# One reciprocal root, one operation less: the layer norm of an eight-core, two-layer transformer kernel

## The chip, the cores and the metric

The kernel runs on the eight cores of one Trainium2 chip. A core has five engines with queues of their own: TensorE (PE in the profile, its weight loads PEld), VectorE (DVE), ScalarE (ACT), GpSimd (POOL) and SyncE (SP), which here starts the DMAs. They meet only at semaphores. The metric is the time on the device, in microseconds, of the slowest core. All eight cores run one program on different data and exchange nothing while they run.

## The reference

Two post-norm transformer layers on x of 4 x 512 x 512 in float32. Layer 0 is a windowed attention with 32 query heads, 8 key and value heads and rotary positions; layer 1 is a causal attention with 32 heads of 16 and linear biases. Each attention and each feed-forward is added to its input and normalised. Cut to what matters:

```
def _layernorm(x, axis=-1, eps=1e-05):
    m = jnp.mean(x, axis=axis, keepdims=True)
    v = jnp.var(x, axis=axis, keepdims=True)
    return (x - m) / jnp.sqrt(v + eps)
...
x = _layernorm(x + _L0_attn_ref(x, ...), axis=-1)
x = _layernorm(x + _L0_ffn_ref(x, ...), axis=-1)
x = _layernorm(x + _L1_attn_ref(x, ...), axis=-1)
x = _layernorm(x + _L1_ffn_ref(x, ...), axis=-1)
```

The feed-forward is silu(x1) * x2 with x1, x2 the two halves of x w12 + b12, followed by w3 and b3.

## The kernel before

Each pair of cores has one batch of 512 tokens. In layer 0 both compute all 512 tokens, as four tiles of 128 tokens (`TT`); from layer 1's queries on, each core has only its own 256, as two tiles. Every product is made of three float32 matmuls (lines 573 to 575): high by high, low by high, high by low, where the high part is a cast to a shorter float32 (`fp32r`) and the low part the rest. So each activation and each weight is split: ScalarE casts the high part (line 1148), VectorE subtracts it for the low part (`low`, line 1479); weights are split by GpSimd, in pieces of 256 columns, one cast (line 438) and one subtraction (line 440) by turns, as soon as SyncE's DMA has put them in the stage buffer.

The order of the work on each engine is written out by hand, and every engine runs its list in order. The residual stream is `xn`. It is normalised eight times by tiles (`LN_TILES`): norms 0 and 1 are the first norm of layer 0 on tiles 0, 1 and 2, 3; norms 2 and 3 the second; norms 4 and 5 are the first norm of layer 1 on one tile each (`OWN_TILES` 0 and 2), norms 6 and 7 its second. A norm is, all on VectorE:

- `ln_stats`: `bn_stats` and `bn_aggr` for each tile (lines 1668, 1669), mean and variance in `meanvar`;
- `ln_rsqrt(ln, steps)`: step 0 makes a first guess y of the reciprocal root with integer operations (lines 1686 to 1688), for both tiles in one instruction each. Steps 1 to 3 are Newton steps on a column for each tile: z = y * y * half (line 1693), y = (z + 1.5) * y (line 1698). With two tiles the two columns go by turns, and each instruction waits only for its own column's last;
- `ln_apply`: xn = (xn - mean) * y for each tile (line 1705).

Norms 0, 1, 2, 3, 5 and 7 run whole (`layernorm`). Norm 4 is placed in pieces in quad 6 of layer 1's softmax: statistics, steps 0 and 1, two low parts of keys, steps 2 and 3, apply. Norm 6 is placed in pieces in the last feed-forward:

```
            ln_rsqrt(6, (0,))
            own_add(1, 0)
            ln_rsqrt(6, (1, 2))
            own_gate(1, 0)
            ln_rsqrt(6, (3,))
            own_add(1, 1)
            own_gated_low(1, 0)
            own_gate(1, 1)
            ln_apply(6)
```

After a norm TensorE transposes `xn` (line 636 for norms 0 to 3, line 1003 for norms 4 and 5), ScalarE and VectorE split the transposes, and the next projections follow. Before norm 0's and norm 5's transposes TensorE runs filler transposes of the identity (line 648; `LN_FILL` 24, `OWN_LN_FILL` 14). Norms 1 and 2 are followed on VectorE by gates of the feed-forward (lines 1717 to 1719: `ffn_gate`) and their low parts (`gated_low`). In norm 6's list `own_add` is line 1823, `own_gate` lines 1830 and 1831. Norm 6 and 7 are followed by the stores of the output (line 425).

Of the kernel before, what the change touches and what calls it, by code (L numbers as in the profile page):

```python
# [32 lines left out]
EPS = 1e-5  # L33
# [19 lines left out]
def build(nc, x, xT, weights, b12, b12_rows, battn, bias_rows, rope, mask0, rel, ident, headscale, out):  # L53
    f32, f32r, i32 = mybir.dt.float32, mybir.dt.float32r, mybir.dt.int32
    ALU, ACT = mybir.AluOpType, mybir.ActivationFunctionType
    ctx = ExitStack()
    with ctx:
        def sb(name, shape, dt=f32):
            return ctx.enter_context(nc.sbuf_tensor(name, shape, dt))

        def sem(name):
            return ctx.enter_context(nc.semaphore(name))
# [37 lines left out]
        meanvar = sb("meanvar", [P, 2, 2])  # L100
        newton = sb("newton", [P, 3, 2])
# [133 lines left out]
        c_dve = sem("vector_chain")  # L235
# [1230 lines left out]
        def _(dve):  # L1466
            count = [0]

            def link(ins):

                count[0] += 1
                ins.then_inc(c_dve, 1)
                dve.wait_ge(c_dve, count[0])
# [201 lines left out]
            def ln_slot(ln, i):  # L1675

                return OWN_TILES.index(LN_TILES[ln][i]) if len(LN_TILES[ln]) == 1 else i

            def ln_rsqrt(ln, steps):

                first = ln_slot(ln, 0)
                cols = slice(first, first + len(LN_TILES[ln]))
                half, y = newton[:, 0, cols], newton[:, 1, cols]
                for step in steps:
                    if step == 0:
                        link(nc.vector.tensor_scalar(half, meanvar[:, cols, 1], EPS, -0.5, ALU.add, ALU.mult))
                        link(nc.vector.tensor_scalar(y.bitcast(i32), half.bitcast(i32), 1, None, ALU.logical_shift_right))
                        link(nc.vector.tensor_scalar(y.bitcast(i32), y.bitcast(i32), -1.0, RSQRT_MAGIC, ALU.mult, ALU.add))
                        continue
                    for k in range(first, cols.stop):  # L1690
                        half_k, y_k, z_k = (newton[:, j, k:k + 1] for j in range(3))
                        dve.wait_ge(c_dve, count[0] - (cols.stop - first) + 1)
                        nc.vector.tensor_scalar(z_k, y_k, y_k, half_k, ALU.mult, ALU.mult).then_inc(c_dve, 1)  # L1693
                        count[0] += 1
                    for k in range(first, cols.stop):
                        half_k, y_k, z_k = (newton[:, j, k:k + 1] for j in range(3))
                        dve.wait_ge(c_dve, count[0] - (cols.stop - first) + 1)
                        nc.vector.tensor_scalar(y_k, z_k, 1.5, y_k, ALU.add, ALU.mult).then_inc(c_dve, 1)
                        count[0] += 1
                dve.wait_ge(c_dve, count[0])  # L1700

# [6 lines left out]
            def layernorm(ln):  # L1708
                ln_stats(ln)
                ln_rsqrt(ln, range(4))  # L1710
                ln_apply(ln)
# [192 lines left out]
            for n in range(QUADS):  # L1904
# [16 lines left out]
                if n == 0:  # L1921
                    l1_q_low(3)
                    l1_values(3)
                elif n == 2:
                    l1_k_low(0, 1)
                    l1_k_low(1, 1)
                elif n == 6:
                    ln_stats(4)
                    ln_rsqrt(4, (0, 1))
                    l1_k_low(2, 1)  # L1930
                    l1_k_low(3, 1)
                    ln_rsqrt(4, (2, 3))
                    ln_apply(4)
                elif n == 5:
                    l1_residual(0)
                elif n == 7:
                    own_xT_low(0)
                elif n in (8, 9):
                    own_add(0, n - 8)
# [126 lines left out]
```

## Time and profile before

| what | value |
|---|---|
| median of 3 runs | 515.38 us (515.29 to 515.74) |
| the profiled execution | 516.0 us |
| its span on the slowest core (core 5) | 514.2 us |
| spans of the eight cores | 509.5 to 514.2 us |
| PE busy | 487.9 us (95%) |
| DVE busy | 416.8 us (81%), 891 instructions |
| ACT busy | 297.7 us (58%) |
| POOL busy | 338.7 us (66%) |

The span runs from the first to the last instruction of a core; the time of an execution is a little longer. Busy shares are means over the whole: they do not tell who is waited for at a norm. The first norm starts near 350 us, so the eight norms lie in the last third of the span.

### The profile page before, as it was taken

Reading aid. Unit: us, or ns where it says so; the run is one execution under the profiler, and the core shown is the slowest. Engines: PE = TensorE matmul, PEld = TensorE weight load, DVE = VectorE, ACT = ScalarE, POOL = GpSimd, SP = SyncE. Lnnn points to the kernel's source line nnn. Section 1 sums busy time; section 2 is a strip of 40 time slices with the busy share of each in tenths; the row PEclk is TensorE's granted clock in tenths of the full one; section 3 lists DMA queues with packets and bytes.
Section 4 is the critical chain, followed back from the end, with each engine's and each line's share of the span. In section 5 each row is a group of like instructions: output and inputs, shape, how many; then the busy total and the mean of one; then the engine's idle time right before and its main releaser. Section 6 shows DMA issues by size and latency. Waiting matters only on the chain.

```text
span 514.2 us, 9669 instructions; the slowest of 8 cores (509.5 to 514.2 us)
## 1 busy us (share of the span) xinstructions
PE 487.9 (95%) x3298; PEld 419.1 (82%) x3298; DVE 416.8 (81%) x891; ACT 297.7 (58%) x813; POOL 338.7 (66%) x502
## 2 busy tenths in 40 slices
PE   8999899999999999999999999999999999989892
PEld 7877788888888988888888888878997977667671
DVE  2868989989989888987987987968969788875775
ACT  3467657657756766657666766650312477777500
POOL 0659989999798993991970990798945866145110
PEclk9999999999999999999999999999999999999998
DMA  7346132321313221221220121123041322001001
GB/s 143 119 117 217 45 108 77 103 83 64 100 63 103 83 70 53 83 78 47 83 77 6 54 70 42 41 83 122 24 122 64 103 83 85 0 3 43 1 1 41
DMA packets 13009, 37.36 MB, mean 73 GB/s; under 512 B 1824, under 2 KB 2080, under 8 KB 12832
## 3 DMA queue, kind: packets, MB, share of 16 engines
q1 hardware_dynamic: 12960, 36.73, 23.2%
q8 instruction: 27, 0.44, 0.4%
q14 instruction: 22, 0.18, 0.1%
HBM read 36.20 MB, written 0.52 MB: 71 GB/s over the span
## 4 chain that ended last, share of the span: by engine, by line
PE 74%; DVE 10%; ACT 5%; DMA 4%; POOL 3%; issue 2%; SPq 1%; DVEq 0%; POOLq 0%; ACTq 0%
PE bank L573 21%; PE bank L575 21%; PE bank L574 21%; PE bank L944 3%; PE bank L739 2%; DMA stage<-in_w_kv 2%; ACT probs L1330 2%; DMA stage<-in_w_q 2%; PE bank L932 1%; PE bank L963 1%; POOL wq_l L440 1%; DVE pT_hl L1479 1%; ACT ring L1330 1%; DVE newton L1693 1%; PE bank L1024 1%
## 5 line engine op out<-in xcount | busy, mean ns | idle before, releaser
L438 POOL CAST wq_h<-stage 128x256 fp32r<-128x256 f32 x92 | 49.7, 540 | 62.3 <-PE bank L575 49.3
L440 POOL TENSOR_TENSOR wo_l<-stage,wo_h 128x256 fp32r<-128x256 f32 x96 | 84.4, 880 | 7.7
L440 POOL TENSOR_TENSOR wq_l<-stage,wq_h 128x256 fp32r<-128x256 f32 x92 | 77.1, 838 | 7.4
L1148 ACT ACTIVATE work<-bank 64x512 f32<-64x512 f32 (+3 forms) x113 | 63.9, 570 | 24.0 <-PE bank L575 15.4
L573 PE MATMUL bank<-xT_h,wq_h 128*128 128x512 f32 (+1 forms) x200 | 72.2, 361 | 3.9 <-POOL wq_l L440 2.0
L575 PE MATMUL bank<-xT_h,wq_l 128*128 128x512 f32 (+1 forms) x200 | 70.5, 352 | 0.0
L574 PE MATMUL bank<-xT_l,wq_h 128*128 128x512 f32 (+1 forms) x200 | 70.3, 352 | 0.0
L573 PE MATMUL bank<-wo_h,aT_hl 128*128 128x512 f32 x152 | 60.8, 400 | 2.3 <-DVE aT_hl L1479 1.4
L574 PE MATMUL bank<-wo_l,aT_hl 128*128 128x512 f32 x152 | 59.4, 391 | 0.0
L575 PE MATMUL bank<-wo_h,aT_hl 128*128 128x512 f32 x152 | 59.4, 391 | 0.0
L438 POOL CAST wo_h<-stage 128x256 fp32r<-128x256 f32 x96 | 57.1, 595 | 2.8 <-PE bank L575 2.8
L1194 ACT ACTIVATE probs<-bank,negmax 128x128 f32<-128x128 f32 x128 | 45.4, 368 | 11.8 <-DVE negmax L1533 11.8
L1148 ACT ACTIVATE pT_hl<-ring 128x896 fp32r<-128x896 f32 x32 | 30.5, 954 | 27.5 <-DVE ring L1548 27.5
L1204 ACT ACTIVATE probs<-probs,recips 128x128 f32<-128x128 f32 x128 | 41.2, 394 | 8.0 <-DVE recips L1539 7.4
L573 PEld LDWEIGHTS bank<-xT_h,wq_h 128*128 128x128 f32 x200 | 37.9, 189 | 9.3 <-POOL wq_l L440 2.4
L438 POOL CAST wkv_h<-stage 128x256 fp32r<-128x256 f32 x46 | 22.7, 492 | 30.6 <-DMA stage<-in_w_kv 20.7
L1479 DVE TENSOR_TENSOR pT_hl<-ring,pT_hl 128x896 fp32r<-128x896 f32 x32 | 38.7, 1211 | 4.8 <-ACT pT_hl L1148 3.4
L575 PEld LDWEIGHTS bank<-xT_h,wq_l 128*128 128x128 f32 x200 | 37.8, 189 | 5.5
L440 POOL TENSOR_TENSOR wkv_l<-stage,wkv_h 128x256 fp32r<-128x256 f32 x46 | 39.2, 852 | 3.7
L574 PEld LDWEIGHTS bank<-xT_l,wq_h 128*128 128x128 f32 x200 | 37.9, 190 | 4.3
L1148 ACT ACTIVATE q_hl<-work 128x512 fp32r<-128x512 f32 x32 | 20.3, 634 | 36.3 <-DVE work L1507 36.3
L1504 DVE TENSOR_TENSOR work<-bank,tables 128x512 f32<-128x512 f32 x40 | 27.5, 686 | 15.1 <-ACT work L1148 14.9
(167 smaller groups left out, 1430.6 us busy)
## 6 DMA issues: line engine op xcount, KB each, us to landing
stage<-in_w_o SPq DMA_DIRECT2D x16, 512.0 KB, 3.6
stage<-in_w_q SPq DMA_DIRECT2D x14, 512.0 KB, 3.8
stage<-in_w_kv SPq DMA_DIRECT2D x16, 256.0 KB, 2.6
stage<-in_w_down SPq DMA_DIRECT2D x4, 512.0 KB, 3.5
probs<-in_xT SPq DMA_DIRECT2D x4, 256.0 KB, 5.7
stage<-in_w_q SPq DMA_DIRECT2D x4, 256.0 KB, 8.6
xn<-in_x SPq DMA_DIRECT2D x1, 1024.0 KB, 7.8
stage<-in_w_up0a SPq DMA_DIRECT2D x2, 512.0 KB, 4.0
```

Of the source, the lines that this page charges most:

```text
L438: nc.gpsimd.tensor_copy(w_h[key][:, piece], raw).then_inc(s_high, 1)
L440: last = nc.gpsimd.tensor_tensor(w_l[key][:, piece], raw, word(w_h[key][:, piece]), ALU.subtract)
L573: nc.tensor.matmul(out_ap, ah, bh, start=first, stop=False, skip_group_check=skip)
L574: nc.tensor.matmul(out_ap, ah, bl, start=False, stop=False, skip_group_check=skip)
L575: return nc.tensor.matmul(out_ap, al, bh, start=False, stop=last, skip_group_check=skip)
L944: last = nc.tensor.transpose(T[u % 2][:, j * P:(j + 1) * P], probs_ring[u % RING][:, j * P:(j + 1) * P], ident_t[:, :])
L1148: return nc.scalar.activation(dst, src, ACT.Copy)
L1194: nc.scalar.activation(probs[:, h % 2, i, :], S_pair[i // 2][:, i % 2, 1, :], ACT.Exp, bias=negmax[:, col:col + 1], scale=1.0, accum_out=s ...
L1204: last = nc.scalar.activation(pr, pr, ACT.Copy, scale=recips[:, c0 + i:c0 + i + 1])
L1330: last = nc.scalar.activation(pr, pr, ACT.Exp, bias=negmax1[:, nm:nm + 1], scale=-1.0, accum_out=sums1[:, scored(u // 4)[0], t, u % 4:u % ...
L1479: return nc.vector.tensor_tensor(dst, src, word(high), ALU.subtract)
L1504: nc.vector.tensor_tensor(rot, src[:, :], cos_t, ALU.mult) \
```

## The change

The second and third Newton step become one step of third order. `half` is now scaled by 1 / 2.25, so that y tends to 1.5 times the reciprocal root and z to -0.5. Step 1 is as before. Then step 2 is z = y * y * half and z' = (z + 5/3) * z, and step 3 is y = (z' + 1.25) * y, which takes the factor 1.5 out again. The places at which the steps are called stay the same.

```
-                        link(nc.vector.tensor_scalar(half, meanvar[:, cols, 1], EPS, -0.5, ALU.add, ALU.mult))
+                        link(nc.vector.tensor_scalar(half, meanvar[:, cols, 1], EPS, -0.5 / 2.25, ALU.add, ALU.mult))
...
+                    if step < 3:
+                        for k in range(first, cols.stop):
+                            half_k, y_k, z_k = (newton[:, j, k:k + 1] for j in range(3))
+                            dve.wait_ge(c_dve, count[0] - (cols.stop - first) + 1)
+                            nc.vector.tensor_scalar(z_k, y_k, y_k, half_k, ALU.mult, ALU.mult).then_inc(c_dve, 1)
+                            count[0] += 1
                     for k in range(first, cols.stop):
                         half_k, y_k, z_k = (newton[:, j, k:k + 1] for j in range(3))
                         dve.wait_ge(c_dve, count[0] - (cols.stop - first) + 1)
...
+                        if step == 2:
+                            nc.vector.tensor_scalar(z_k, z_k, 5.0 / 3.0, z_k, ALU.add, ALU.mult).then_inc(c_dve, 1)
+                        else:
+                            nc.vector.tensor_scalar(y_k, z_k, 1.5 if step == 1 else 1.25, y_k, ALU.add, ALU.mult) \
+                                .then_inc(c_dve, 1)
                         count[0] += 1
```

Only VectorE's list changes. In the changed kernel line 1694 is z (before: 1693), line 1700 is z', line 1702 is y (before: 1698), and the lines behind are five higher (1705 is now 1710, 1717 is 1722, 1823 is 1828, 1830 is 1835). VectorE's list at norm 7, the same for norms 5 and 7, and by pairs (x2) for norms 0 to 3:

```order
-L1693 TENSOR_SCALAR newton<-newton 128x1
-L1698 TENSOR_SCALAR newton<-newton 128x1
-L1693 TENSOR_SCALAR newton<-newton 128x1
-L1698 TENSOR_SCALAR newton<-newton 128x1
-L1693 TENSOR_SCALAR newton<-newton 128x1
-L1698 TENSOR_SCALAR newton<-newton 128x1
-L1705 TENSOR_SCALAR xn<-xn,meanvar,newton 128x512
+L1694 TENSOR_SCALAR newton<-newton 128x1
+L1702 TENSOR_SCALAR newton<-newton 128x1
+L1694 TENSOR_SCALAR newton<-newton 128x1
+L1700 TENSOR_SCALAR newton<-newton 128x1
+L1702 TENSOR_SCALAR newton<-newton 128x1
+L1710 TENSOR_SCALAR xn<-xn,meanvar,newton 128x512
```

Six one-column operations stand before the apply in the kernel before, five in the changed one.

VectorE's list at norm 6 in the kernel before, from the addition of the first half's bias to the low part of the first gated half:

```order
L1823 TENSOR_TENSOR probs<-bank,stage 128x512
L1693 TENSOR_SCALAR newton<-newton 128x1
L1698 TENSOR_SCALAR newton<-newton 128x1
L1693 TENSOR_SCALAR newton<-newton 128x1
L1698 TENSOR_SCALAR newton<-newton 128x1
L1830 SCALAR_TENSOR_TENSOR work<-work,probs 128x256
L1831 SCALAR_TENSOR_TENSOR probs<-work,probs 128x256
L1693 TENSOR_SCALAR newton<-newton 128x1
L1698 TENSOR_SCALAR newton<-newton 128x1
L1823 TENSOR_TENSOR probs<-bank,stage 128x512
L1479 TENSOR_TENSOR aT_hl<-bank,aT_hl 128x2x128
```

And the same piece in the changed kernel:

```order
L1828 TENSOR_TENSOR probs<-bank,stage 128x512
L1694 TENSOR_SCALAR newton<-newton 128x1
L1702 TENSOR_SCALAR newton<-newton 128x1
L1694 TENSOR_SCALAR newton<-newton 128x1
L1700 TENSOR_SCALAR newton<-newton 128x1
L1835 SCALAR_TENSOR_TENSOR work<-work,probs 128x256
L1836 SCALAR_TENSOR_TENSOR probs<-work,probs 128x256
L1702 TENSOR_SCALAR newton<-newton 128x1
L1828 TENSOR_TENSOR probs<-bank,stage 128x512
L1479 TENSOR_TENSOR aT_hl<-bank,aT_hl 128x2x128
```

The four operations in front of the gate stay four; between the gate and the next addition one is left of two. At norm 4 it is steps 2 and 3 together, behind the low parts of the keys, that go from four operations to three.

## Rows read from the trace of the kernel before

**Rows 1.** Spans and granted clocks of the two slowest cores.

```profile
core 5: 514.2 us, clock 0.997
...
core 7: 513.2 us, clock 0.994
```

**Rows 2.** The page's part 4, shares of the span by engine.

```profile
PE 74%; DVE 10%; ACT 5%; DMA 4%; POOL 3%; issue 2%; SPq 1%; DVEq 0%; POOLq 0%; ACTq 0%
```

**Rows 3.** The Newton lines on core 5: ns min/median/max, first and last start.

```profile
L1693 DVE TENSOR_SCALAR newton<-newton x36: 263/266/274, 352.9 to 510.6; 128x1 f32<-128x1 f32 x36
...
L1698 DVE TENSOR_SCALAR newton<-newton x36: 202/212/216, 353.3 to 510.9; 128x1 f32<-128x1 f32 x36
```

**Rows 4.** Timeline, norm 2 on VectorE, core 5: start us, us, engine.

```profile
386.70 0.45 DVE L1693 TENSOR_SCALAR newton<-newton 128x1 f32<-128x1 f32 x2
387.07 0.33 DVE L1698 TENSOR_SCALAR newton<-newton 128x1 f32<-128x1 f32 x2
387.44 1.42 DVE L1705 TENSOR_SCALAR xn<-xn,meanvar,newton 128x512 f32<-128x512 f32 x2
...
388.78 0.28 DVE L1717 TENSOR_SCALAR work<-work 128x256 f32<-128x256 f32 x1
```

**Rows 5.** Timeline, the same stretch on GpSimd, core 5.

```profile
386.45 0.74 POOL L440 TENSOR_TENSOR wq_l<-stage,wq_h 128x256 fp32r<-128x256 f32 x1
387.13 0.40 POOL L438 CAST wq_h<-stage 128x256 fp32r<-128x256 f32 x1
387.61 0.97 POOL L440 TENSOR_TENSOR wq_l<-stage,wq_h 128x256 fp32r<-128x256 f32 x1
```

**Rows 6.** Timeline, TensorE behind norm 2 on core 5, idle time in brackets.

```profile
391.82 0.47 PE L573 MATMUL bank<-wo_h,aT_hl 128*128 128x512 f32 x1 [0.84 <-DVE aT_hl L1479]
```

**Rows 7.** Timeline, norm 2 on core 0, GpSimd's last subtraction and the apply.

```profile
382.34 0.73 POOL L440 TENSOR_TENSOR wq_l<-stage,wq_h 128x256 fp32r<-128x256 f32 x1
...
383.33 1.00 DVE L1705 TENSOR_SCALAR xn<-xn,meanvar,newton 128x512 f32<-128x512 f32 x2
```

**Rows 8.** Timeline, the same two on core 2.

```profile
386.23 0.74 POOL L440 TENSOR_TENSOR wq_l<-stage,wq_h 128x256 fp32r<-128x256 f32 x1
...
386.68 1.02 DVE L1705 TENSOR_SCALAR xn<-xn,meanvar,newton 128x512 f32<-128x512 f32 x2
```

**Rows 9.** Timeline, TensorE's transposes after norms 0, 1 and 3, core 5.

```profile
356.02 1.04 PE L636 MATMUL bank<-ident_t,xn 128*128 128x128 f32 x8
...
366.47 1.03 PE L636 MATMUL bank<-ident_t,xn 128*128 128x128 f32 x8
...
402.97 1.03 PE L636 MATMUL bank<-ident_t,xn 128*128 128x128 f32 x8
```

**Rows 10.** Timeline, norm 3's apply on VectorE, core 5.

```profile
400.81 1.42 DVE L1705 TENSOR_SCALAR xn<-xn,meanvar,newton 128x512 f32<-128x512 f32 x2
```

**Rows 11.** Timeline, norm 5: two Newton operations and TensorE's wait, core 5.

```profile
492.63 0.27 DVE L1693 TENSOR_SCALAR newton<-newton 128x1 f32<-128x1 f32 x1
...
492.93 0.21 DVE L1698 TENSOR_SCALAR newton<-newton 128x1 f32<-128x1 f32 x1
...
494.35 0.66 PE L1003 MATMUL bank<-ident_t,xn 128*128 128x128 f32 x4 [0.45 <-DVE xn L1705]
```

**Rows 12.** Timeline, TensorE's wait in quad 6, behind norm 4, core 5.

```profile
462.69 0.66 PE L944 MATMUL bank<-ident_t,probs 128*128 128x128 f32 x4 [0.90 <-DVE xT_l L1479]
```

**Rows 13.** Timeline, norm 6's neighbourhood on three engines, core 5.

```profile
501.55 0.69 DVE L1823 TENSOR_TENSOR probs<-bank,stage 128x512 f32<-128x512 f32 x1
501.60 0.39 ACT L1148 ACTIVATE aT_hl<-bank 128x256 fp32r<-128x256 f32 x1 [1.99 <-PE bank L1039]
502.15 0.41 DVE L1479 TENSOR_TENSOR aT_hl<-bank,aT_hl 128x256 fp32r<-128x256 f32 x1
...
502.62 0.50 PE L573 MATMUL bank<-wkv_h,aT_hl 128*128 128x512 f32 x1 [1.06 <-DVE aT_hl L1479]
```

**Rows 14.** Timeline, norm 7's apply, VectorE's last instruction, core 5.

```profile
511.17 0.55 DVE L1705 TENSOR_SCALAR xn<-xn,meanvar,newton 128x512 f32<-128x512 f32 x1
```

More of the change, by code:

```diff
@@ L1692, in ln_rsqrt @@
                         dve.wait_ge(c_dve, count[0] - (cols.stop - first) + 1)
[L1693 to L1698, printed above, removed]
+                        if step == 2:
[3 more added lines that the diff above has]
+                                .then_inc(c_dve, 1)
                         count[0] += 1
```

## The prediction

> **What bounds the kernel now.** I read the spans of the cores first. The slowest is core 5 with 514.2 us [rows 1]; the profiled execution took 516.0 us, so 1.8 us lie around the span. The median of the runs shown is 515.38, 0.62 below the profiled one. I make the sum in spans of the profiled execution and take it off 515.38. Second, the chain of waits by engine: TensorE 74%, VectorE 10% [rows 2]. So what VectorE saves counts only where the chain runs through VectorE, and the question is, for each of the eight layer norms, who is late there. Third, the Newton lines: 36 + 36 instructions on one column, 263 to 274 ns (median 266) for the first half of a step (L1693) and 202 to 216 ns (212) for the second (L1698) [rows 3]. Then the timelines around each layer norm (numbered 0 to 7 as in the code).
>
> **What an instruction is worth.** The twelve tiles had three steps of two operations, and have now one such step, then z, z', y. z' is an immediate add and a multiplication by a one-column pointer, the form of L1698, so it takes that operation's place in time. What goes is one L1693 per tile, 12 in all (12 x 266 ns = 3.2 us of busy time). On the path it is worth its distance to the next instruction, not its duration: in a norm of two tiles 387.07 - 386.70 = 0.37 us for the pair [rows 4]; in a norm of one tile 492.93 - 492.63 = 0.30 us [rows 11]. The form of z', with the same column as tensor and as pointer, is not in the trace. The nearest rows are L1698 and L1693, 212 and 266 ns; I take 212, since it shares that line's form; at 266 it would cost 0.05 us more per place, and no one-column row of this form is under 202.
>
> **Norms whose gain is hidden.** Norms 0, 1 and 3 end in TensorE's transposes of xn (L636). These start at 356.02, 366.47 and 402.97, and none has a wait in its row [rows 9]: in front of them TensorE is busy with its filler transposes (norm 0) or with projections. Norm 3 applies from 400.81 to 402.23 [rows 10], 0.74 us before its transposes: cover enough, and the norm starts earlier as well if norm 2 gains. Norm 4 sits among the softmax tiles; TensorE's wait after it is 0.90 us for the low part of x transposed [rows 12], which waits for ScalarE's turn at the high part, not for VectorE. I count 0 for these four. If their cover were gone, norms 0, 1 and 3 would give 0.37 us each and norm 4 would give 0.30.
>
> **Norm 2, the doubtful one.** After L1705 the same engine has two gates (L1717 to L1719) and the low parts, and TensorE stands 0.84 us for the low part [rows 6]. So VectorE is late here, and 0.37 us should come through whole. But GpSimd is at that moment splitting the query weights, a cast and a subtraction by turns. The pair of L1705 takes 1.42 us on core 5 [rows 4] against 1.00 us on core 0 [rows 7]. GpSimd's subtraction at 387.61 took 0.97 us where the one at 386.45 took 0.74 [rows 5]: it was held 0.23 us, until 387.84, which is 0.40 after L1705 started, and it ended at 388.58; the second L1705 ended 0.28 behind it, at 388.86. On core 0 GpSimd had ended at 383.07, before L1705 at 383.33 [rows 7], and nobody was held. So the two engines take turns at such operations. One-column Newton operations are not held: L1693 and L1698 are regular all through [rows 3, 4].
> Now move L1705 0.37 us ahead, to 387.07. GpSimd's cast runs 387.13 to 387.53. If the cast gets its turn first, the first L1705 ends 0.28 behind it, at 387.81, and lets GpSimd go 0.15 us before that (as today: 0.40 of 0.55 us), at 387.66; the subtraction ends 387.66 + 0.74 = 388.40, the second L1705 at 388.68. Today 388.86, so 0.18 gained. If L1705 gets in first, the cast and then the subtraction are pushed behind it, and L1717 has to let the subtraction pass, which by the same arithmetic (387.47 + 0.40 + 0.15 + 0.74 = 388.76) ends its own work 0.14 behind, at 388.90 against 388.78 + 0.28 = 389.06 today: 0.16. Either way about 0.16 us of the 0.37 comes through on core 5. On core 2 GpSimd's last subtraction ends at 386.97 [rows 8]; L1705 started at 386.68 and lost nearly nothing. Started at 386.31 it still can't end before 386.97 + 0.28 = 387.25, against 386.68 + 0.55 + 0.03 = 387.26 today: gain 0.01. On core 0 it is 383.33 - 0.37 = 382.96 against GpSimd's end at 383.07; its first 0.13 us need no turn, so the whole 0.37 comes. The bounds of this term are 0 and 0.37, and I take core 5's 0.16, since it is the slowest core and lies between.
> The Trainium skill (SBUF — State Buffer, section "SBUF: two separate sides") says that VectorE and GpSimd share one pair of SBUF ports as an exclusive lock, held for the whole instruction by the one that starts first. The trace agrees that they exclude each other, but L1705 lets go 0.40 us after its start, not at its 0.55. By the page's wording the subtraction would end 0.15 us later and the norm's gain would shrink from 0.16 to nearly 0, for a total of 514.6.
>
> **Norm 5.** One tile, TensorE waits 0.45 us for it after its filler [rows 11], more than the 0.30 us. All of it comes through: 0.30.
>
> **Norm 6.** Its steps stand between the pieces of the last feed-forward. Steps 1 and 2 were four operations and stay four (z, y, z, z'): 0 in front of the gate at L1830. Step 3 was two and is one, so the addition at 501.55 starts 0.30 earlier and ends near 501.93. But the low part behind it also needs ScalarE's high part, which ends at 501.60 + 0.39 = 501.99 [rows 13]; it can start about 502.02 instead of 502.15: 0.13. TensorE's wait at 502.62 goes with it [rows 13]. Bounds 0.10 and 0.30; I take 0.13. L1705 of this norm has slack on both sides.
>
> **Norm 7.** The output is stored behind it, nothing else is left [rows 14]: 0.30.
>
> **Sum.** 0.16 + 0.30 + 0.13 + 0.30 = 0.89 us; 515.38 - 0.89 = 514.49, I say 514.5 (0.17% faster). A change within 0.2%, that is 1.03 us, can hardly be told from none here, so this stands just inside.
>
> **Rivals.**
> 1. The whole of norm 2 comes through: the slowest core is one like core 0, where GpSimd is done. 0.37 + 0.73 = 1.10, 514.3, just outside 0.2%. For it: five of eight cores show the pattern of core 0, 1.00 to 1.01 us for that pair [rows 7], and the unprofiled runs are 0.62 us below the profiled one, in which core 5 lost 0.41 there. Against it: the two slowest, 5 and 7 [rows 1], are not among them (core 7 shows the pattern of core 2 [rows 8]).
> 2. Every norm counts, if I misread who is late: 4 x 0.37 + 4 x 0.30 = 2.7, 512.7. Against it are the rows of TensorE without a wait [rows 9].
> 3. Slower: at norm 2 GpSimd's split lands one or two pieces later relative to the norm than in the run before (on core 5 it ended inside the pair of L1705, on core 0 before it). Then the second L1705 and both L1717 each wait a turn, up to 0.41 us each as in [rows 4], 1.23 in all, against 0.73 that norms 5 to 7 give: 515.38 + 0.50 = 515.9. It decides once more than 0.73 us is lost there, which takes at least two such turns. One turn alone leaves 515.1. Against it: the split starts by the landing of its weights, which the change does not touch.
> 4. The change doesn't do what it says: z' slow, as if held (L1705's 0.41) at every place: 0.3 to 0.4 more in each of four places eats the gain, 515.3 to 515.8. The order shows five instructions where six were, with the same waits; and all 72 Newton operations have even times.
>
> **How the numbers follow.** Chances: forecast (norm 2 gives 0 to 0.2) 0.49, rival 1 0.34, rival 2 0.04, rival 3 with its milder form 0.09, rival 4 0.04. The forecast's own range is 514.3 to 514.8. The 80% range reaches over rival 1 and part of 3: 513.9 to 515.3. Faster by over 0.2% (under 514.35): two thirds of rival 1, a third of the forecast, since the bound is 0.15 us away, and rival 2: 0.43. Slower by over 0.2% (over 516.4): 0.02, raised to 0.05 since slowest cores can change. Within: 0.52.
>
> **What would show it.** In the profile after: 12 instructions fewer on VectorE, 24 of the two-pointer form; z' at 200 to 216 ns. Norms 0, 1, 3: L636 again without a wait. Norm 2: the L1705 pair (now L1710) takes longer, not shorter, on cores where GpSimd is still splitting, and its start moves 0.37 us while the start of L1717 moves less. Norm 5: TensorE's wait 0.45 shrinks to 0.15. Norm 6: VectorE's low part now waits for ScalarE in its row. Norm 7: from statistics to store 0.30 shorter. A time under 514.2 would mean that a norm that I hold for hidden is not, or that norm 2 gives more than its instructions; one over 515.2 that turns with GpSimd or z' took back what the others gave.

## The result and the profile after

The changed kernel took 514.15 us (median of 8 runs) where the kernel before took 515.89 in the same comparison: a ratio of 0.9967, 95% interval 0.9952 to 0.9982. Two more comparisons of the same two kernels gave 0.9978 (0.9965 to 0.9991) and 0.9988 (0.9968 to 1.0008). The interval of the third still takes in 1. The forecast was 514.5, 0.17% less. One of the changed kernel's eight runs took 531.9 us, with two cores at granted clocks of 0.94 and 0.93, and runs of that kind are left out of every ratio and every mean of spans here. So the change makes the kernel faster, by about 0.2% (0.9 to 1.1 us); the 1.74 us between the first two medians is more than the change gives, as the experiments show.

Spans of three cores of the changed kernel, to set beside [rows 1]:

```profile
core 2: 509.0 us, clock 0.996
...
core 5: 509.3 us, clock 0.998
...
core 7: 511.8 us, clock 0.996
```

Core 5 was the slowest before and is among the fastest now. That is a warning: the slowest core is another one in each execution.

The page of the changed kernel, parts 1 and 4 (busy us, share, instructions; shares of the span in the chain), to set beside the table of before and [rows 2]:

```profile
PE 488.0 (95%) x3298; PEld 419.0 (82%) x3298; DVE 414.5 (81%) x879; ACT 296.6 (58%) x813; POOL 338.4 (66%) x502
...
PE 76%; DVE 10%; ACT 5%; issue 3%; DMA 2%; POOL 2%; SPq 1%; DVEq 0%; ACTq 0%; POOLq 0%
```

VectorE has 12 instructions fewer (891 to 879), all else is as before. The Newton lines of the changed kernel (ns min/median/max), to set beside [rows 3]:

```profile
L1694 DVE TENSOR_SCALAR newton<-newton x24: 262/266/274, 351.8 to 508.0; 128x1 f32<-128x1 f32 x24
L1700 DVE TENSOR_SCALAR newton<-newton x12: 203/212/215, 352.8 to 508.3; 128x1 f32<-128x1 f32 x12
L1702 DVE TENSOR_SCALAR newton<-newton x24: 202/210/215, 352.2 to 508.5; 128x1 f32<-128x1 f32 x24
```

z' (line 1700) costs 212 ns, what L1698 cost.

**Stages instead of spans.** Before norm 0 both kernels run the same instructions, and yet the first L636 (TensorE's transposes behind norm 0) starts anywhere from 351.9 to 356.0 us on the eight cores of the kernel before. What comes behind it can be compared core by core without that scatter. I read these marks from the timelines of all cores: the four groups of L636, the three last residual additions on VectorE (r5, r6, r7, the ones in front of norms 5, 6 and 7), norm 5's apply, and the end of the last apply. Means over eight cores, us:

| stretch | before, 1st | before, again (e1) | after, 1st | after (e2) | after (e12) |
|---|---|---|---|---|---|
| span's start to 1st L636 (norm 0 at its end) | 354.44 | 355.04 | 353.79 | 354.68 | 353.83 |
| 1st to 3rd L636 (norm 1) | 33.92 | 33.98 | 33.92 | 33.96 | 33.95 |
| 3rd to 4th L636 (norm 2) | 12.58 | 12.42 | 12.39 | 12.34 | 12.26 |
| 4th L636 to r5 (norms 3, 4) | 86.70 | 86.68 | 86.75 | 86.74 | 86.74 |
| r5 to norm 5's apply | 3.99 | 3.99 | 3.67 | 3.68 | 3.68 |
| norm 5's apply to r6 | 2.16 | 2.16 | 2.17 | 2.16 | 2.16 |
| r6 to r7 (norm 6) | 11.28 | 11.29 | 11.18 | 11.16 | 11.16 |
| r7 to end (norm 7) | 4.54 | 4.54 | 4.22 | 4.22 | 4.23 |
| 1st L636 to end | 155.16 | 155.06 | 154.31 | 154.27 | 154.18 |

Norms 5 and 7 give 0.32 us each, norm 6 gives 0.11, norm 2 about 0.2, norms 0, 1, 3 and 4 nothing. Together 0.86 us.

Two things have to be added. Norm 0 lies in front of its first mark: there the filler decides, since the first L636 starts 2.61 to 2.62 us behind the first filler transpose (L648) on every core of both kernels. And the stretch from the fourth L636 to r5 grew, from 86.67 to 86.70 us in all kernels with three Newton steps or with the new step in some norms only (the late split below apart) to 86.73 to 86.75 in all with the new step in every norm. These 0.05 us arise about 31 us behind the fourth L636, in the softmax tiles, and are lost again; what causes them is open.

**Norm 2.** The slowest core of the changed kernel (core 7), VectorE and GpSimd in one timeline (start us, us, engine, line), to set beside [rows 4, 5]:

```profile
384.89 0.45 DVE L1694 TENSOR_SCALAR newton<-newton 128x1 f32<-128x1 f32 x2
385.25 0.34 DVE L1700 TENSOR_SCALAR newton<-newton 128x1 f32<-128x1 f32 x2
...
385.50 0.33 DVE L1702 TENSOR_SCALAR newton<-newton 128x1 f32<-128x1 f32 x2
385.80 0.73 POOL L440 TENSOR_TENSOR wq_l<-stage,wq_h 128x256 fp32r<-128x256 f32 x1
385.88 1.39 DVE L1710 TENSOR_SCALAR xn<-xn,meanvar,newton 128x512 f32<-128x512 f32 x2
387.19 0.28 DVE L1722 TENSOR_SCALAR work<-work 128x256 f32<-128x256 f32 x1
```

The apply's pair takes 1.39 us: GpSimd's last subtraction, begun 0.08 us ahead, runs to 386.53, and only then does the first of the two get on: by itself it takes 0.93 us and ends at 386.81. Core 7 took 1.02 us for that pair before and reached the gate 7.28 us after its residual addition in both kernels: its whole gain was taken back.

Core 1 of the same run:

```profile
385.15 1.62 DVE L1710 TENSOR_SCALAR xn<-xn,meanvar,newton 128x512 f32<-128x512 f32 x2
385.21 0.40 POOL L438 CAST wq_h<-stage 128x256 fp32r<-128x256 f32 x1
385.69 0.80 POOL L440 TENSOR_TENSOR wq_l<-stage,wq_h 128x256 fp32r<-128x256 f32 x1
```

This is the case that the prediction worked out for core 5: the cast, begun 0.06 us after the apply, gets its turn first and ends at 385.61; the first apply takes 0.74 us and ends 0.28 behind it, at 385.89; the subtraction is held 0.06 us (0.80 in place of 0.74) and ends at 386.49; the second apply ends at 385.15 + 1.62 = 386.77, 0.28 behind it.

**Norm 5.** TensorE behind it, core 7 of the changed kernel, weight load and transposes, to set beside [rows 11]:

```profile
492.39 0.42 PEld L1003 LDWEIGHTS bank<-ident_t,xn 128*128 128x128 f32 x4 [0.37 <-DVE xn L1710]
492.39 0.66 PE L1003 MATMUL bank<-ident_t,xn 128*128 128x128 f32 x4
```

The weight load's wait was 0.68 us on core 5 before and is 0.37, 0.31 less; the transposes' own wait, 0.45 before, is too short now to be shown.

**Norm 6.** Its neighbourhood on core 7, to set beside [rows 13]:

```profile
499.26 0.69 DVE L1828 TENSOR_TENSOR probs<-bank,stage 128x512 f32<-128x512 f32 x1
499.63 0.38 ACT L1148 ACTIVATE aT_hl<-bank 128x256 fp32r<-128x256 f32 x1 [1.99 <-PE bank L1039]
...
500.05 0.42 DVE L1479 TENSOR_TENSOR aT_hl<-bank,aT_hl 128x256 fp32r<-128x256 f32 x1
...
500.53 0.50 PE L573 MATMUL bank<-wkv_h,aT_hl 128*128 128x512 f32 x1 [0.93 <-DVE aT_hl L1479]
```

The addition ends at 499.95, but the low part starts at 500.05, 0.04 behind the end of ScalarE's high part (500.01): ScalarE is the late one now, and it had itself waited for TensorE (1.99 us for L1039). TensorE's wait went from 1.06 to 0.93.

**Norm 7**, VectorE's last operations on core 7, to set beside [rows 14]: three in front of the apply instead of four.

```profile
507.99 0.27 DVE L1694 TENSOR_SCALAR newton<-newton 128x1 f32<-128x1 f32 x1
508.30 0.21 DVE L1700 TENSOR_SCALAR newton<-newton 128x1 f32<-128x1 f32 x1
508.55 0.21 DVE L1702 TENSOR_SCALAR newton<-newton 128x1 f32<-128x1 f32 x1
508.80 0.55 DVE L1710 TENSOR_SCALAR xn<-xn,meanvar,newton 128x512 f32<-128x512 f32 x1
```

### The profile page after: what moved, and what is told of

It reads as the page before. It is cut to its first block, busy times and chain, and to the rows that moved or that the text cites. A ratio compares the mean times of both kernels' runs of the same rounds, so it can differ in the third digit from the quotient of the medians.

```text
span 511.8 us, 9657 instructions; the slowest of 8 cores (509.0 to 511.8 us)
## 1 busy us (share of the span) xinstructions
PE 488.0 (95%) x3298; PEld 419.0 (82%) x3298; DVE 414.5 (81%) x879; ACT 296.6 (58%) x813; POOL 338.4 (66%) x502
## 4 chain that ended last, share of the span: by engine, by line
PE 76%; DVE 10%; ACT 5%; issue 3%; DMA 2%; POOL 2%; SPq 1%; DVEq 0%; ACTq 0%; POOLq 0%
PE bank L573 22%; PE bank L575 21%; PE bank L574 21%; PE bank L944 2%; PE bank L739 2%; DMA stage<-in_w_kv 2%; ACT probs L1330 2%; PE bank L932 1%; PE bank L963 1%; DVE probs L1772 1%; PE bank L1024 1%; DVE work L1782 1%; POOL wq_l L440 1%; DVE pT_hl L1479 1%; PE bank L747 1%
## 5 line engine op out<-in xcount | busy, mean ns | idle before, releaser
L438 POOL CAST wq_h<-stage 128x256 fp32r<-128x256 f32 x92 | 48.6, 528 | 61.5 <-PE bank L575 51.3
L440 POOL TENSOR_TENSOR wkv_l<-stage,wkv_h 128x256 fp32r<-128x256 f32 x46 | 38.0, 826 | 3.7
```

The costliest lines, as they stand in the source:

```text
L438: nc.gpsimd.tensor_copy(w_h[key][:, piece], raw).then_inc(s_high, 1)
L440: last = nc.gpsimd.tensor_tensor(w_l[key][:, piece], raw, word(w_h[key][:, piece]), ALU.subtract)
```

## The experiments

Two questions were open. Is the measured 1.74 us the change, or the change and the start's scatter? And is norm 2's share really set by GpSimd's turns?

**e1: the kernel before, unchanged, against itself.**

> The kernel before once more, unchanged, timed against itself. It shows how far two sets of runs of one program lie apart. Theory A (the medians of the first comparison, 1.74 us apart, hold some 0.85 us of gain behind norm 0's transposes and the rest is scatter of the start, which all cores have before the first line that the change touches): ratio 1.000 with an interval of some 0.1% to 0.2% either way, the first L636 of the eight cores spread over 3 to 4 us again. Theory B (the change itself gives 1.7 us, part of it before norm 0): ratio 1.000 within 0.05%, and the mean start of L636 at 354.4 us again, not near the 353.8 of the changed kernel.

Measured: ratio 1.0008 (0.9987 to 1.0029); first L636 from 352.1 to 361.2 us. Two of its cores:

```profile
core 2: 509.2 us, clock 0.998
...
core 7: 518.8 us, clock 0.992
```

Core 7 had its first L636 at 361.17 and took 155.11 us from there, core 2 had it at 352.05 and took 154.72: 9.1 of the 9.6 us between them lie in front of the first L636. They arise in the first 50 us. There TensorE was busy 47.9 us with 287 matmuls on core 2 and 41.3 us with 228 on core 7, whose granted clock was 0.91 from 30 to 50 us against 1.00 on core 2; from 50 to 300 us both ran about as many, 1448 and 1452. What core 7 waited for at the start was not followed. Theory B had the mean first L636 at 354.4 us again; it was at 355.04. The interval of a kernel against itself is 0.2% wide to either side, as wide as the effect looked for.

**e2 and e12: the changed kernel again.**

> The changed kernel once more. From the first L636 to the end of the last apply each core took 155.16 us on average before and 154.31 after. Theory A: the same 0.85 us here, and a ratio of 0.9983 (0.9 us), whose interval may reach 0.997. Theory B: ratio 0.9966 again (1.7 us), with the mean first L636 about 0.6 to 0.9 us earlier than in the unchanged kernel.

> The changed kernel once more, beside the one with the earlier load. By its own stages 154.3 us from the first L636 to the end, 0.85 less than before; for the whole, if the scatter of the start averages out, 0.9983 of the time before. The rival of 1.7 us: 0.9967.

Measured: 0.9978 (0.9965 to 0.9991) and 0.9988 (0.9968 to 1.0008), medians 1.1 and 1.0 us apart; the stages are in the table above and repeat within 0.13 us. Averaged over the spans of all eight cores, which scatters less than the slowest core does, the change is worth 512.02 - 511.01 = 1.01 us (33 and 10 runs, standard errors 0.07 and 0.12) and 511.79 - 510.67 = 1.12 us (27 and 10 runs, 0.07 and 0.10). Theory A holds in the main: 1.7 us does not repeat. The second interval just takes in theory B's 0.9966 and the third does not; the mean spans, with standard errors of 0.14 and 0.12 us on the difference, are clear of it. That 0.86 us from the stages and 1.0 to 1.1 us from the spans don't meet exactly is left open; the difference is about two standard errors, and the stages come from three profiled executions.

**e5: third order only in norms 5 and 7.**

```
+THIRD = (5, 7)
...
-  ... EPS, -0.5 / 2.25, ALU.add, ALU.mult
+  ... EPS, -0.5 / 2.25 if ln in THIRD else -0.5, ALU.add, ALU.mult
-                    if step < 3:
+                    if step < 3 or ln not in THIRD:
```

(and the two constants of the step by the same condition; e6 and e7 have other norms in THIRD)

> The third-order step only in norms 5 and 7, the others with three Newton steps as before. My account: 0.32 us less from norm 5's L1808 to its apply, 0.32 less from the last L1842 to the end, nothing between; 0.64 of the whole gain, from the first L636 to the end of the last apply 154.5 us against 155.16. The rival that norms 0 to 4 give most: under 0.3 us less.

Measured: r5 to apply 3.67, r7 to end 4.22, r6 to r7 11.28, norm 2's stretch 12.48, total 154.46. As expected: 0.32 + 0.32 and nothing else.

**e6: third order only in norm 2.**

> The third-order step only in norm 2. My account: the start of norm 2's L1705 moves 0.37 us forward against its L1732, and what comes out at the next gate is 0 to 0.37 us by core, according to where GpSimd's split stands: 0.37 on cores where its last subtraction has ended before the apply starts, near 0 where it has not; 0.2 us on average. The rival that norm 2 gives its whole 0.37 everywhere: all cores 0.37 shorter from L636 of norm 2 to L636 of norm 3.

Measured: norm 2's stretch 12.24 on average, total 154.88, and by core 12.34, 11.99, 12.30, 11.92, 11.92, 12.84, 12.32, 12.33. That is 0.26 us under the 12.50 which forty cores with the old norm 2 average, where I had expected 0.2. The rival (0.37 everywhere) would have no core at 12.84, since the longest of those forty is 13.02. The spread is that of the turns, cut off at 11.92 (see e3 and e4).

**e7: third order only in norms 0, 1, 3 and 4.**

> The third-order step only in norms 0, 1, 3 and 4. My account: all four are covered, 0 us, from the first L636 to the end 155.1 to 155.2 us on average as before, the four L636 groups without a wait. The rival that norm 0, 1 or 3 counts: 0.37 us for each that does; norm 4: 0.30.

Measured: 33.94, 12.52, 86.67, then 3.99, 2.16, 11.29, 4.54; total 155.10, against 155.16 and 155.06. No group of L636 has a wait in its row, on any core. These marks show norms 1, 3 and 4. For norm 0, in front of them, it is the filler: first L648 to first L636 is 2.61 to 2.62 us here too. Seven of the twelve removed instructions (three pairs and one) are worth nothing.

**e8: how much more could norm 5 give?**

```
-            layernorm(5)
+            ln_stats(5)
+            ln_rsqrt(5, (0, 1))
+            ln_apply(5)
```

> The kernel before with norm 5 cut to its first Newton step (steps 2 and 3 are left out there, so the root is coarser): four operations fewer, 1.1 us of VectorE's time. It asks how much more could be had at norm 5. My account: TensorE's filler transposes end 0.45 us before norm 5 is applied, so 0.45 us is all that comes through, then L1003 has no wait and the filler sets its start, 0.65 us earlier work of VectorE is lost. The rival that TensorE follows VectorE all the way: 1.1 us.

The kernel leaves out two Newton steps of norm 5, so its root is coarser. Measured: r5 to apply 3.99 to 2.87 (1.12 us less), but apply to r6 2.16 to 2.62 (0.46 more). So 0.66 us comes through, not 0.45: the cap is there, but its size was misread. TensorE on core 1 of this kernel, end of the filler and start of the transposes:

```profile
495.07 0.60 PE L648 MATMUL bank<-ident_t 128*128 128x128 f32 x4
495.50 0.60 PE L1003 MATMUL bank<-ident_t,xn 128*128 128x128 f32 x4
```

The transposes start at 495.50, while the filler's rows run to 495.67: when nothing is waited for, the next matmul starts 0.17 us before the last one's row ends. A wait in brackets counts only from that end. So a bracketed 0.45 us stood for about 0.2 us more of real slack.

**e3 and e4: GpSimd out of the way, by a late split.** GpSimd starts on the query weights only when norm 2 is applied, in the kernel before (e3) and in the changed one (e4). Line numbers in both are one higher than in the kernel they come from.

```
             pool.wait_ge(s_up, 4 + 2)
+            pool.wait_ge(s_ln, LN_DONE[2] + 2)
             split("query1")
```

> The kernel before, but GpSimd starts to split layer 1's query weights only when norm 2 is applied, so that it is idle while norm 2 runs. Nothing is left out. Theory T (VectorE and GpSimd take turns, and norm 2 loses to that): the L1705 pair of norm 2 takes 1.00 us on all eight cores (before: 1.00 to 1.42), L1686 to L1688 take 0.17 us each (before one or two of them 0.28 to 0.71), so norm 2's stretch is 0.5 to 1.0 us shorter; from L1732 of norm 2 to its L1717 about 7.0 us on all cores, before 7.0 to 7.75. The split ends near 398.5 instead of 388.6, and the later splits move 4 to 10 us back; TensorE needs the query weights at 406.7, so nothing new waits: 0.3 to 0.8 us faster than before, about 515.0 where before is 515.6. Theory N (the L1705 times have nothing to do with GpSimd): the same 1.00 to 1.42 us.

> The changed kernel with the same late split. Theory T: with GpSimd out of the way the removed pair of L1693 in norm 2 is worth its whole 0.37 us on every core, against 0.19 us on average in the changed kernel of the comparison. So against the late split without the change: 0.37 + 0.30 + 0.10 + 0.30 = 1.1 us less from the first L636 to the end, all cores within 0.1 us of each other; ratio to before about 0.9970. Theory N: the gain at norm 2 is scattered between 0 and 0.4 as before, total gain against the late split without the change 0.85.

Measured: VectorE does as theory T says. From residual to gate it takes 6.72 us on all eight cores in e3 (before: 6.97 to 7.75) and 6.36 in e4: no scatter left, and the removed pair worth 0.36 us. But the stretch between the transposes goes from 12.07 to only 11.92, 0.15 us. I had expected 0.37. TensorE is the late one there now, core 2 of e4:

```profile
390.17 1.03 PE L637 MATMUL bank<-ident_t,xn 128*128 128x128 f32 x8
390.96 0.48 PE L574 MATMUL bank<-wo_h,aT_hl 128*128 128x512 f32 x1
```

The down projection follows the transposes without a wait, where the kernel before had 0.84 us of it on core 5 [rows 6]. So norm 2 has a floor of 11.92 us, set by TensorE: all eight cores of e4 stand on it. Two cores of the changed kernel stood on it already, and three of e6 stood on it or near it (11.92, 11.92, 11.99). And the late split itself brings no time: ratio 1.0001 (0.9988 to 1.0013) for e3 and 0.9987 (0.9964 to 1.0009) for e4. Norm 2's stretch is 0.43 us shorter in e3 than the average of 12.50, but the stretch from the fourth L636 to r5 grew from 86.70 to 87.21 us. In core 2 of e3 TensorE has a new wait there, in front of the first scores:

```profile
407.52 0.34 PE L933 MATMUL bank<-k_hl,v_hl 32*128 32x128 f32 x4 [0.45 <-issue]
```

The row does not name who ends it, but it is another turn. The late split moved GpSimd's addition of a bias (L463) from 2.8 to 6.4 us behind the fourth L636, onto the first low part of the queries, for which the scores wait (core 2 of e3, then core 0 of the kernel before):

```profile
405.30 1.59 DVE L1755 SCALAR_TENSOR_TENSOR q_l<-tables,headscale_t,v_hl 128x256 fp32r<-128x256 f32 x1 [0.74 <-ACT v_hl L1323]
405.31 1.30 POOL L463 TENSOR_TENSOR xn<-xn,bias_t 128x512 f32<-128x512 f32 x1
```

```profile
404.85 0.61 DVE L1754 SCALAR_TENSOR_TENSOR q_l<-tables,headscale_t,v_hl 128x256 fp32r<-128x256 f32 x1 [0.74 <-ACT v_hl L1322]
```

The low part takes 1.59 us in place of 0.61 and ends at 406.89, 0.28 behind GpSimd's end at 406.61, the same 0.28 as at norm 2. The first scores start 8.62 to 8.70 us behind the fourth L636 on the eight cores of e3 and 8.15 before. My expectation of 0.3 to 0.8 us missed this: I had checked only that the weights were in time. From the first L636 to the end e3 took 155.28 us and e4 154.15. The difference of 1.13 is the 1.1 that I expected, but by luck: norm 2 gave 0.15 of its 0.37, and 0.24 more came from the stretches in front of it and behind it (34.02 to 33.92, 87.21 to 87.07), for which I had counted nothing. In e4 the bias addition starts 0.2 us ahead of the low part, and the scores start at 8.41 to 8.46.

**e9 and e10: the same by an earlier load.** SyncE starts the load of the query weights ahead of a bias row that has to wait for GpSimd.

```
-            load_bias(1, 4)
             load("query1")
+            load_bias(1, 4)
```

> The changed kernel, but SyncE starts the load of layer 1's query weights before the load of the next bias row, which waits for GpSimd's bias additions; so the weights land some 3 us earlier (near 376 instead of 379) and GpSimd's split of them is over before norm 2 is applied. Theory T: the L1710 pair takes 1.00 us on all cores, norm 2's residual to gate 6.4 to 7.0 us by how step 0 meets the last pieces, and from the third to the fourth group of L636 11.9 to 12.3 us, about 12.1 on average against 12.37 in two runs of the changed kernel; 11.92 is the floor, since TensorE has no wait left there in the changed kernel with the late split. Nothing else moves (86.7 us from there to norm 5, unlike the late split's 87.1): total 154.0 against 154.3. Theory N: no change, 154.3.

> The kernel before with the same earlier load. Theory T: third to fourth group of L636 about 12.2 to 12.3 us against 12.50 on average in five runs with the old norm 2, total 154.9 against 155.1. Then the change on top (the run before this one) is worth about 0.75 in norms 5 to 7 and 0.15 to 0.3 in norm 2, since TensorE's floor of 11.92 caps it. Theory N: 12.50 and 155.1.

Measured: here GpSimd still splits during the norm's first steps, but is always through before the apply. Norm 2's stretch is 12.66 us on average without the change (12.63 to 12.68 on the eight cores) and 12.29 with it (12.28 to 12.32). The difference is 0.34 to 0.39 us on every core: the whole of the removed pair. The transposes behind norms 2 and 3 on core 0, first e10:

```profile
388.39 1.03 PE L636 MATMUL bank<-ident_t,xn 128*128 128x128 f32 x8
...
401.05 1.03 PE L636 MATMUL bank<-ident_t,xn 128*128 128x128 f32 x8
```

then e9:

```profile
388.60 1.03 PE L636 MATMUL bank<-ident_t,xn 128*128 128x128 f32 x8
...
400.89 1.03 PE L636 MATMUL bank<-ident_t,xn 128*128 128x128 f32 x8
```

Yet 12.66 is worse than the 12.50 that forty cores with the old norm 2 average, and 12.29 is no better than the 12.29 that forty cores with the new norm 2 average. In e10 VectorE and GpSimd meet at step 0, core 0:

```profile
382.65 0.73 POOL L440 TENSOR_TENSOR wq_l<-stage,wq_h 128x256 fp32r<-128x256 f32 x1
382.70 0.71 DVE L1686 TENSOR_SCALAR newton<-meanvar 128x2 f32<-128x2 f32 x1
383.33 0.40 POOL L438 CAST wq_h<-stage 128x256 fp32r<-128x256 f32 x1
383.44 0.30 DVE L1687 TENSOR_SCALAR newton<-newton 128x2 int32<-128x2 int32 x1
```

An operation on two columns takes 0.71 us, since it must let the subtraction pass. I had expected 12.2 to 12.3 for e10 from the average of the meetings at step 0; instead all eight cores fall into the same one, and a costly one. For e9 I had expected 12.1 and a total of 154.0. Totals are 155.25 (e10) and 154.23 (e9); ratios 1.0000 (0.9988 to 1.0013) and 0.9992 (0.9976 to 1.0009). Neither beats the changed kernel.

**e11: norm 6's last operation moved.**

```
-            ln_rsqrt(6, (3,))
             own_add(1, 1)
             own_gated_low(1, 0)
+            ln_rsqrt(6, (3,))
```

> The changed kernel with norm 6's last Newton operation moved from before the second addition to behind the next low part, so that the addition starts 0.25 us earlier still. My account: the low part behind the addition is held by ScalarE's high part since the change, so nothing more comes out: from norm 6's residual to the last residual 11.17 us as in the changed kernel. The rival that VectorE is still the late one there: 11.17 - 0.25 = 10.9.

Measured: r6 to r7 11.16, as in the changed kernel (11.16 to 11.18). Core 6:

```profile
499.89 0.69 DVE L1828 TENSOR_TENSOR probs<-bank,stage 128x512 f32<-128x512 f32 x1
...
500.40 0.38 ACT L1148 ACTIVATE aT_hl<-bank 128x256 fp32r<-128x256 f32 x1 [1.99 <-PE bank L1039]
...
500.82 0.42 DVE L1479 TENSOR_TENSOR aT_hl<-bank,aT_hl 128x256 fp32r<-128x256 f32 x1 [0.23 <-ACT aT_hl L1148]
```

The low part now shows its wait for ScalarE, 0.23 us, and nothing is gained: ScalarE's high part, which follows TensorE's L1039, bounds norm 6.

## Why the prediction was right, and where it was not

- **The total.** Forecast 0.89 us, measured 0.86 by stages and 1.0 to 1.1 by mean spans. The first comparison's 1.74 us (0.33%) lay beyond the 0.2% that I had called likeliest not to be passed; it holds some of the start's scatter, but the average of the three ratios, 0.9978, is over 0.2% as well. "Within 0.2%" at 0.52 against "faster" at 0.43 was the wrong way round by that little. That 514.5 lies so near the measured 514.15 is in part luck: the forecast starts from 515.38, the median of three runs, and the same kernel's median of eight was 515.89, from which the same 0.89 us leads to 515.0. The sign for a time under 514.2 came up, but what it was to mean did not hold: no norm counted as hidden gave anything (e7), and norm 2 gave less than its instructions.
- **What an instruction is worth.** The distance to the next instruction, not the duration: 0.36 to 0.37 us for a pair (e4, e9 against e10) and 0.32 for one, where I had read 0.37 and 0.30. z' as cheap as the operation whose form it has: 212 ns.
- **The hidden norms.** Right, and shown by e7 for norms 1, 3 and 4 (155.10 us against 155.16 and 155.06) and by the filler's unchanged 2.61 to 2.62 us for norm 0. The 0.05 us that the softmax tiles lose again in the changed kernel were not foreseen.
- **Norm 2.** The term was 0.16, the measured mean 12.50 - 12.29 = 0.21 (forty cores of five profiled executions each way). The arithmetic of the turns held to 0.01 us in the case that it was made for (core 1: 1.62 us for the pair, 1.61 worked out) and in the one worked out on core 2, which core 7 ran into both times (7.28 us to the gate before and after; core 2 itself met GpSimd elsewhere this time and went from 7.28 to 6.59). What failed is the choice between them: I took core 5's value because core 5 was the slowest. Which core is slowest changes from one execution to the next with its start, so the term should have been the mean over cores. Also missing among the bounds was TensorE's floor: even with GpSimd away the term is 0.15 in e4, since TensorE has its own work. On the same forty cores each way VectorE reaches the gate 0.24 us earlier (7.23 to 6.99), so of the pair's 0.36 us the turns take 0.12 on average and the floor about 0.04.
- **Norm 5.** 0.32 for 0.30. That TensorE waits longer than the gain was right; 0.45 us as the size of that cover was not, it is 0.66 (e8).
- **Norm 6.** 0.11 for 0.13, and for the reason given (e11). The sign that I named, a wait in the row of the low part, appears only in e11; in the changed kernel the gap is 0.10 us and no bracket is printed.
- **Norm 7.** 0.32 for 0.30.
- **Rivals.** The whole of norm 2 (1) happens on some cores and, with the load moved, on all; its total of 1.10 us is as near to the mean spans as mine is to the stages, and it is norm 2's own stretch, 0.21 and not 0.37, that decides against it; every norm (2) fell with e7; a turn later (3) is seen on single cores (12.84 and 12.89 us in e6 and e2 against 13.02 on core 5 before) and never outweighed the rest; z' slow (4) fell with its row.
- **The lock.** That VectorE and GpSimd exclude each other, as the Trainium skill (SBUF — State Buffer, section "SBUF: two separate sides") says, is shown by e3 and e4, where all scatter in VectorE's way to the gate goes with GpSimd. Its "for the whole instruction" is off by about the same 0.15 us in the changed kernel: on core 1 the subtraction was held to 385.75, while the first apply ended at 385.89. So these two engines meet not only at semaphores.

## What to carry to other kernels

An operation on one column removed from a chain was worth its start-to-start distance here, and only where somebody waited for the chain's end; five of twelve counted. A wait in a row is not enough by itself: TensorE waits 0.90 us behind norm 4 for a low part of VectorE [rows 12], and e7 gained nothing there. Where two engines share a resource by turns, moving one of them earlier can cost a turn, so count the mean over cores and executions, not the profiled slowest core. And when a change is worth less than the scatter of the start, compare stages that begin behind it, core by core: they showed norm 6's 0.11 us in all three executions of the changed kernel, where the interval of the kernel before against itself reached 0.3%.

## What the runs showed of the hardware

- The wait in brackets on a matmul counts from the modelled end of the one before, 0.17 us after the next could have started (e8); slack read from it is about that much too small (0.45 us shown, 0.66 found).
- Operations on a single column with a pointer (L1693, L1698) kept their 0.20 to 0.28 us in all fourteen traces, while GpSimd was splitting beside them; operations on two columns with immediates (L1686) took 0.17 us without it (e3, e4) and up to 0.73 beside it.
- The apply at norm 2 (0.93 us in place of 0.55) and the low part of the queries in e3 (1.59 in place of 0.61), when they had to let GpSimd pass, ended 0.28 us behind GpSimd's end; the two-column L1686 ended 0.03 behind it (e10).
- Two cores of one execution, with the same instructions, differed by 9.1 us at one point some 350 us in (352.05 and 361.17 in e1), a lag from the first 50 us, and the slowest core's number carries that.
